# Gate and up products of the first shared group, moved into the last bodies of both attentions

## The chip, the cores and the metric

One Trainium2 chip, one core of it. The metric is device time of one launch in microseconds (us): the median of the runs of one kernel. Engines are named as in the profile: PE is TensorE's matmul and PEld its weight load, DVE is VectorE, ACT is ScalarE, POOL is GpSimd, SP is SyncE, which only issues DMAs here.

## The reference, cut to what matters

Two layers, each a gated cross attention and then a mixture of experts with one expert that all tokens share. `x` is 16 blocks of 112 tokens of 256 features; everything is float32.

```python
# layer 0; layer 1 has another attention, F = 512 and two routed experts per token
x = x + tanh(g_xattn[0]) * xattn(layernorm(x), ctx, mask)
h = layernorm(x)                                   # 16 blocks of 112 x 256
shared = (silu(h @ ws1) * (h @ ws3)) @ ws2         # ws1, ws3: 256 x 704, ws2: 704 x 256
routed = for each token: the expert with the highest router score, scaled by its sigmoid
x = x + tanh(g_ffn[0]) * (shared + routed)
```

## The kernel before

**Stages.** For each layer the five engines run the same four stages, each engine through its own program and kept together by semaphores alone: `attention(l)`, the dispatch of tokens to experts (DVE `dispatch`, with two small steps on PE, `ranks` and `table`), the shared expert `shared(l)`, and the routed experts `routed(l)` over tiles of 128 tokens that POOL gathers with indirect DMAs.

**Attention** is a software pipeline over 16 blocks (`NB = 16`). `loop(body)` runs bodies i = -4 to 20. Body i handles the scores and softmax of block i, the context product of block i-1 (PE L955), its projection for block i-2 (L946), which DVE adds into `x` (L1345 in layer 0, L1348 and L1352 in layer 1), then statistics and the root for the layernorm of `x` (up to DVE L1275), the normalised rows of block i-4 (ACT L713), and for block i-5 the turning of these rows on PE (L915), ACT's copy of the turned rows into `xnT` (L670) with the store of the rows to `xn_rows` just ahead of it (L668, a DMA on ACT's queue), the router scores (PE L968) and ACT's copy of them (L726). So in bodies 16 to 20, the drain, ever fewer blocks are left: PE has L915, L946, L955 and L968 in body 16, no L955 from 17 on, and from 18 on only L915 and L968.

**Shared expert.** `GT = 4` blocks make a group of `GN = 448` tokens. `F` is cut into chunks of 128 features: `FC` is 6 in layer 0 (the last chunk has 64) and 4 in layer 1. `group(g)` on PE does, for each chunk, the gate and the up product (L1060, 8 instructions) into banks that alternate, and one chunk later the product back to 256 features (`back`, L1043), which adds up over the chunks in banks 4 to 7. ACT makes silu of the gate (L760) and, in groups 0 and 1, copies the up half out (L765); POOL multiplies the two (L1698). In group 0 of layer 0 ACT also issues the loads of experts 4, 5 and 6 (`load_expert`, four DMAs each, L428 to L436) after chunks 1, 3 and 5.

**Order around the change.** Every engine does its instructions in program order. PE goes through bodies up to 20, then `shared(l)`: group 0 (with `ranks`, L1008 and L1009, after its second chunk), group 1, `table` (L1016), further groups (4 in layer 0; 3 in layer 1, whose last group runs at the kernel's end), then `routed`. POOL makes the constants of the dispatch (`iota`, L1704 to L1712) when attention has ended, and only then the products of group 0. DVE's `dispatch` waits for the constants, for the attention's end and, in the middle, for `ranks`; it ends with the tables that `table` multiplies. After it come `results(0)`, the four additions of group 0 into `x` (L1560), for which PE's first `back` of group 1 waits, since it writes the same banks.

Of the kernel before, what the change touches and what calls it, by code (L numbers as in the profile page):

```python
# [33 lines left out]
LOADS = ({3: 0, 6: 1, 9: 2, 12: 3}, {0: 0, 2: 1, 5: 2, 7: 3, 9: 4, 11: 5, 13: 6, 15: 7})  # L34
ROOT = ((0.703952253, 0.703952253 * 2.38924456), (0.5 * (1.0 + 3.2e-7), 1.5 * (1.0 + 3.2e-7)))
# [99 lines left out]
def flamingo(nc, x, ctx, mask, g_xattn, g_ffn, ln_t_g, ln_t_b, ln_a_g, ln_a_b, Wq, bq, Wk, bk, Wv, bv, ln_p_g,  # L135
# [8 lines left out]
    with stack:  # L144
# [77 lines left out]
        for l in LAYERS:  # L222
# [85 lines left out]
            if l.n == 0:  # L308
# [4 lines left out]
                m.silu_s = Arena((KT, 0, 1024)).take(2, GN)  # L313
            else:
# [4 lines left out]
                m.silu_s = far.take(2, GN)  # L319
# [25 lines left out]
            if l.n == 0:  # L345
                rar = Arena((R, 0, 2688), (R, 3072, 5888))
                m.g = [R[:, 2688:2944], R[:, 5888:6144], R[:, 6144:6400], KT[:, 1024:1280]]
# [11 lines left out]
            m.shared_in = one_layer("f", "shared_in", l)  # L359
            m.iota_done = one_layer("f", "iota_done", l)  # L360
# [103 lines left out]
        def load_shared(eng, l):  # L464
# [6 lines left out]
            if l.n == 0:  # L471
# [3 lines left out]
                          ).then_inc(m.shared_in.sem, 16)  # L475
            if full < l.FC:
                eng.dma_start(m.ws_back[0:l.rows(full), full], b_w[full * P:l.F]).then_inc(m.shared_in.sem, 16)
# [132 lines left out]
        def _(act):  # L610
# [37 lines left out]
            def attention(l):  # L648
                a = A[l.n]

                def body(i, u):
# [77 lines left out]
                    if has(b):  # L729
# [10 lines left out]
                        ins.then_inc(a.q_ready.sem, 1)  # L740
                loop(body)

# [7 lines left out]
            def shared(l, late=False):  # L750
                a, m = A[l.n], B[l.n]

                def group(g):
                    for c in range(l.FC):
# [5 lines left out]
                        nc.scalar.activation(m.silu_s[0:r, c % 2], ps[0:r, c % 2, 0:GN], ACT.Silu  # L760
                                             ).then_inc(m.silu_ready.sem, 1)
                        if g < 2 or late:
# [3 lines left out]
                        if l.n == 0 and g == 0 and c in (1, 3, 5):  # L766
                            load_expert(act, l, 4 * (4 + c // 2), m.weights_in)
# [6 lines left out]
                group(0)  # L774
# [51 lines left out]
        def _(pe):  # L826
# [62 lines left out]
            def attention(l):  # L889
                a = A[l.n]  # L890

                def body(i, u):
# [101 lines left out]
                    if has(b):  # L994
# [6 lines left out]
                        ins.then_inc(a.pT_done.sem, 1)  # L1001
                loop(body)

            def ranks(l):
# [3 lines left out]
                mm(ps[0:T, 4, 0:NB * E], before[0:T], sel, start=True, stop=True)  # L1008
                mm(ps[0:T, 5, 0:NB * E], ones[0:T, 0:T], sel, start=True, stop=True).then_inc(m.disp_pe.sem, 1)  # L1009
# [9 lines left out]
            def shared(l, late=False):  # L1019
# [8 lines left out]
                else:  # L1028
# [3 lines left out]
                    pe.wait_ge(m.shared_in.sem, m.shared_in.at(16 * DMAS[l.n]))  # L1032
                    pe.wait_ge(a.xnT_ready.sem, a.xnT_ready.at(NB))

                def back(g, c):
                    pe.wait_ge(m.mid_ready.sem, m.mid_ready.at(g * l.FC + c + 1))
                    if c == 0 and isinstance(g, int) and g == 0:
                        pe.wait_ge(m.ranks_read.sem, m.ranks_read.at(2))
                    elif c == 0:
# [8 lines left out]
                def group(g):  # L1048
                    for c in range(l.FC):
                        n = g * l.FC + c  # L1050
                        r = l.rows(c)
                        for half, up_bank, free, done in ((0, c % 2, m.silu_ready, m.gate_done),
# [3 lines left out]
                            if g == 2 and c == 0 and half == 1:  # L1056
                                pe.wait_ge(m.tab_read.sem, m.tab_read.at(1))
                            pe.nop(nofuse=True)
# [4 lines left out]
                        if isinstance(g, int) and g == 0 and c == 1:  # L1063
                            ranks(l)
# [3 lines left out]
                if not late:  # L1068
                    for g in range(l.early):
# [77 lines left out]
        def _(dve):  # L1147
# [216 lines left out]

            def dispatch(l):
# [55 lines left out]
                v_.tensor_copy(tot, ps[0:T, 5, 0:NB * E].rearrange("p (b e) -> p b e", b=NB)  # L1421
                               ).then_inc(m.ranks_read.sem, 1)
                v_.tensor_copy(m.rank[0:T], ps[0:T, 4, 0:NB * E].rearrange("p (b e) -> p b e", b=NB)  # L1423
# [7 lines left out]
                while d < NB:  # L1431
# [5 lines left out]
                    d *= 2  # L1437

# [102 lines left out]
            def shared(l, late=False):  # L1541
                m = B[l.n]
                tanh_f = tanh_g[0:T, 2 + l.n:3 + l.n]

                def middles(g):
                    for c in range(l.FC):
# [6 lines left out]
                        v_.tensor_tensor(m.midT_s[0:r, c], m.silu_s[0:r, c % 2], ps[0:r, 2 + c % 2, 0:GN], ALU.mult  # L1553
                                         ).then_inc(m.mid_ready.sem, 1)

                def results(g):
                    dve.wait_ge(m.shared_done.sem, m.shared_done.at(g + 1))
                    for j in range(GT):
                        xt = tile_of(xs, g * GT + j)
# [228 lines left out]
```

## Time and profile before

| | |
|---|---|
| median of 3 runs | 921.67 us (920.12 to 923.67) |
| profiled execution, its own time | 920.95 us |
| its span, first to last instruction | 919.1 us |
| busy share of the span | PE 93%, PEld 65%, DVE 40%, ACT 32%, POOL 19% |
| mean granted TensorE clock | 0.966 of full speed |
| chain that ended last | PE 72% of the span, DVE 7%, issue 3%, ACT 1% |

The profiled execution took 920.95 us by its own clock and spans 919.1 us between its first and last instruction; the 1.85 us around the span lie outside of what the profile shows. A share of busy time is a mean over all stages; the change touches two short stretches, from 133 to 190 us and from 588 to 660 us of the span, and they are read by themselves.

### The profile page before, as it was taken

What the parts mean: (1) busy time and instruction counts of PE and PEld (TensorE: products, weight loads), DVE (VectorE), ACT (ScalarE), POOL (GpSimd) and SP (SyncE); (2) the same over time, 40 slices, a digit from 0 to 9 for tenths busy, and PEclk for the clock granted to TensorE, in tenths of its full rate; (3) what the DMA queues carried; (4) which work ended last, traced back from release to release, by engine and by line L of the source; (5) the groups of instructions that cost most, each with busy time, mean ns of one, the idle gap of its engine ahead of it and who ended that gap; (6) DMA issues with size and microseconds to landing.
All of it is one profiled execution on the core that took longest, in us unless ns stands there. A gap on an engine that the chain in (4) does not pass through costs nothing.

```text
span 919.1 us, 12849 instructions
## 1 busy us (share of the span) xinstructions
PE 852.5 (93%) x3908; PEld 597.3 (65%) x3908; DVE 371.6 (40%) x1361; ACT 293.4 (32%) x693; POOL 175.7 (19%) x202
## 2 busy tenths in 40 slices
PE   7999995999998999999959999889989999999994
PEld 6787883556555676676647888745746666666652
DVE  4799986411112222222246766765111111111117
ACT  2778762231111222222214555423012222222220
POOL 4111100222000222221121010012202333333221
PEclk9999995999999999999979999979899999999998
DMA  7466560522001101102055464400001111111126
GB/s 199 101 195 190 175 197 21 189 94 106 13 0 41 35 24 35 35 28 81 18 136 192 150 222 143 165 11 1 24 6 35 46 47 47 46 46 46 41 63 200
DMA packets 49162, 79.12 MB, mean 86 GB/s; under 512 B 5734, under 2 KB 31852, under 8 KB 49100
## 3 DMA queue, kind: packets, MB, share of 16 engines
q1 hardware_dynamic: 21552, 31.42, 11.8%
q10 hardware_dynamic: 21644, 31.40, 10.3%
q0 software_dynamic: 5904, 15.50, 5.7%
q8 instruction: 36, 0.59, 0.3%
q14 instruction: 26, 0.21, 0.1%
HBM read 65.43 MB, written 12.87 MB: 85 GB/s over the span
## 4 chain that ended last, share of the span: by engine, by line
PE 72%; DVE 7%; issue 3%; DMA 1%; ACT 1%; SPq 0%; DVEq 0%; POOL 0%; ACTq 0%; POOLq 0%
PE ps L1109 24%; PE ps L1124 13%; PE ps L1060 11%; PE ps L1043 6%; PE ps L1132 4%; PE ps L903 2%; PE ps L980 2%; PE ps L955 2%; PE ps L986 1%; PE ps L1093 1%; PE ps L1016 1%; DMA work<-returned 1%; PE ps L933 1%; PE ps L946 1%; DVE x_stream L1632 1%
## 5 line engine op out<-in xcount | busy, mean ns | idle before, releaser
L1109 PE MATMUL ps<-expert_weights,work 128*128 x616 | 232.3, 526 | 1.0 <-issue 0.9
L1109 PEld LDWEIGHTS ps<-expert_weights,work 128*128 128x128 f32 x616 | 114.0, 192 | 85.0 <-issue 54.4
L1124 PE MATMUL ps<-expert_weights,work 128*128 x532 | 128.2, 383 | 1.6 <-ACT work L806 1.6
L1124 PEld LDWEIGHTS ps<-expert_weights,work 128*128 128x128 f32 x532 | 99.1, 190 | 39.3 <-issue 25.3
L1739 POOL DMA_INDIRECT returned<-work,ints x56 | 55.2, 986 | 280.3 <-PE ps L1093 227.8
L806 ACT COPY work<-ps 128x512 f32<-128x512 f32 x56 | 32.8, 586 | 211.5 <-PE ps L1132 211.5
L1060 PE MATMUL ps<-xn_turned,work 128*128 128x448 f32 (+1 forms) x192 | 78.6, 557 | 0.4 <-ACT fixed L726 0.4
L1600 DVE TENSOR_TENSOR work<-work,ps 128x512 f32<-128x512 f32 x35 | 24.1, 688 | 134.5 <-PE ps L1109 134.5
L1730 POOL DMA_INDIRECT work<-xn_rows,ints x51 | 49.6, 972 | 106.0 <-PE ps L1093 72.9
L1597 DVE SCALAR_TENSOR_TENSOR work<-ps,work 128x352 f32<-128x352 f32 x42 | 24.5, 584 | 87.6 <-ACT work L799 66.9
L1687 POOL TENSOR_TENSOR x_stream<-x_stream,layer_constants 112x256 f32<-112x256 f32 x32 | 25.0, 780 | 182.2 <-DVE expert_weights L1282 171.0
L1060 PEld LDWEIGHTS ps<-xn_turned,work 128*128 128x128 f32 (+1 forms) x192 | 35.2, 187 | 34.3 <-issue 33.5
L1585 DVE COPY work<-ps 128x256 f32<-128x256 f32 x56 | 23.8, 425 | 82.1 <-PE ps L1124 82.1
L1060 PE MATMUL ps<-xn_turned,expert_weights 128*128 128x448 f32 x128 | 53.8, 571 | 1.2 <-DVE work L1585 0.8
L1043 PE MATMUL ps<-work 128*112 128x256 f32 (+1 forms) x192 | 45.9, 383 | 0.7 <-DVE expert_weights L1423 0.7
L1043 PEld LDWEIGHTS ps<-work 128*112 128x112 f32 (+1 forms) x192 | 33.1, 176 | 16.6 <-issue 10.1
L1132 PE MATMUL ps<-fixed,work 128*128 128x128 f32 (+1 forms) x266 | 39.4, 277 | 1.6 <-DVE work L1600 0.9
L1060 PEld LDWEIGHTS ps<-xn_turned,expert_weights 128*128 128x128 f32 x128 | 25.6, 202 | 23.5 <-issue 22.9
L1132 PEld LDWEIGHTS ps<-fixed,work 128*128 128x128 f32 (+1 forms) x266 | 30.2, 138 | 13.0 <-issue 6.6
L760 ACT ACTIVATE layer_constants<-ps 128x448 f32<-128x448 f32 (+1 forms) x24 | 13.0, 543 | 79.3 <-PE ps L1060 79.3
L986 PE MATMUL ps<-expert_weights,layer_constants 128*128 128x112 f32 x256 | 36.5, 288 | 1.5 <-ACT expert_weights L661 1.5
L799 ACT ACTIVATE work<-ps 128x512 f32<-128x512 f32 x35 | 20.9, 597 | 50.5 <-PE ps L1109 50.5
(284 smaller groups left out, 1251.1 us busy)
## 6 DMA issues: line engine op xcount, KB each, us to landing
expert_weights<-in_L_ffn_W_dram ACTq DMA_DIRECT2D x24, 512.0 KB, 4.6
work<-in_ctx_dram SPq DMA_DIRECT2D x32, 336.0 KB
expert_weights<-in_L_ffn_w_eDF_dram ACTq DMA_DIRECT2D x14, 704.0 KB, 5.0
expert_weights<-in_L_ffn_w_eFD_dram ACTq DMA_DIRECT2D x7, 640.0 KB, 6.9
xn_rows<-expert_weights ACTq DMA_DIRECT2D x32, 112.0 KB, 2.0
work<-returned SPq DMA_DIRECT2D x16, 224.0 KB, 3.4
expert_weights<-mask_rows SPq DMA_DIRECT2D x16, 164.1 KB, 3.6
work<-returned SPq DMA_DIRECT2D x16, 112.0 KB, 3.1
```

What stands on the lines that cost most here:

```text
L806: nc.scalar.copy(m.midT[:, 0:C1], ps[:, 5, :].rearrange("p (c t) -> p c t", c=C1)).then_inc(m.midT_a.sem, 1)
L986: ins = mm(ps[:, 3, h * T:(h + 1) * T], w[:, k, h * P:(h + 1) * P], a.tT[:, k], start=(k == 0), stop=(k == KD - 1))
L1043: ins = mm(ps[0:T, 4 + j, 0:D], m.midT_s[0:r, c, j * T:(j + 1) * T], m.ws_back[0:r, c], start=(c == 0), stop=(c == l.FC - 1))
L1060: ins = mm(ps[0:r, up_bank, 0:GN], m.ws_gu[:, half, k, c * P:c * P + r], xnT[:, k, bass.ds(g * GN, GN)], start=(k == 0), stop=(k == KD - 1))
L1109: ins = mm(ps[:, 2 * half + h, 0:l.FH], m.gT[:, u % 2, k], w.rearrange("p a f -> p (a f)"), start=(k == 0), stop=(k == KD - 1))
L1124: ins = mm(ps[:, 7, 0:D], m.midT[0:r, c], w, start=(c == 0), stop=(c == l.FC - 1))
L1132: ins = nc.tensor.transpose(ps[0:r, 5 + c // C1, (c % C1) * P:(c % C1 + 1) * P], m.mid[:, c * P:c * P + r], ident)
L1597: v_.scalar_tensor_tensor(mid, ps[:, 2 + h, 0:l.FH], m.gslot[:, bass.ds(i, 1)], silu, ALU.mult, ALU.mult).then_inc(m.rmid_ready.sem, 1)
L1600: v_.tensor_tensor(mid, silu, ps[:, 2 + h, 0:l.FH], ALU.mult).then_inc(m.rmid_ready.sem, 1)
L1687: g_.tensor_tensor(tile_of(xs, b), tile_of(xs, b), offset[0:T], ALU.add).then_inc(a.xb_ready.sem, 1)
L1730: g_.indirect_dma_start(out=m.g[i % 4], out_offset=None, in_=rows, in_offset=bass.IndirectOffsetOnAxis(ap=slot_token[:, i:i + 1], axis=0)) ...
L1739: g_.indirect_dma_start(out=yg[l.n][:, :], out_offset=bass.IndirectOffsetOnAxis(ap=slot_dest[:, i:i + 1], axis=0), in_=m.yo[:, i % 2], in_ ...
```

## The change

In bodies 15 to 15 + FC - 1 of either attention (`DRAIN = NB - 1`), PE, ACT and POOL each get one chunk of group 0 at the end of the body: `first_chunk(l, c)` with the gate product into bank 0 and the up product into bank 1, ACT's silu and up copy (and, in layer 0, the expert loads after chunks 1, 3 and 5), POOL's product `middle`. `shared(l)` then only has the `back` products of group 0, with `ranks` after the third; `ranks` writes banks 2 and 3 instead of 4 and 5. DVE's `results` of group 0 moves into `dispatch`, behind the running sums. The weights to gate and up get a semaphore of their own, apart from the weights back (`back_in`), and some buffers another place. The arithmetic is the same.

```diff
+DRAIN = NB - 1
@@ buffers of layer 0
-                m.silu_s = Arena((KT, 0, 1024)).take(2, GN)
+                m.silu_s = [KT[:, 0:GN], R[:, 5888:5888 + GN]]
@@ ACT, attention
+                    if 0 <= i - DRAIN < l.FC:
+                        first_chunk(l, i - DRAIN)
                 loop(body)
+            def first_chunk(l, c):
+                m = B[l.n]
+                r = l.rows(c)
+                act.wait_ge(m.gate_done.sem, m.gate_done.at(c + 1))
+                if c > 1:
+                    act.wait_ge(m.mid_ready.sem, m.mid_ready.at(c - 1))
+                nc.scalar.activation(m.silu_s[c % 2][0:r], ps[0:r, 0, 0:GN], ACT.Silu).then_inc(m.silu_ready.sem, 1)
+                act.wait_ge(m.up_done.sem, m.up_done.at(c + 1))
+                nc.scalar.copy(m.midT_s[0:r, c], ps[0:r, 1, 0:GN]).then_inc(m.up_copied.sem, 1)
+                if l.n == 0 and c in (1, 3, 5):
+                    load_expert(act, l, 4 * (4 + c // 2), m.weights_in)
@@ ACT, shared
-                group(0)
                 gates(l)
@@ PE, attention
+                    if 0 <= i - DRAIN < l.FC:
+                        first_chunk(l, i - DRAIN)
                 loop(body)
+            def first_chunk(l, c):
+                a, m = A[l.n], B[l.n]
+                r = l.rows(c)
+                if c == 0:
+                    pe.wait_ge(m.shared_in.sem, m.shared_in.at(32))
+                    pe.wait_ge(a.kT_ready.sem, a.kT_ready.at(NB))
+                    pe.wait_ge(a.xnT_ready.sem, a.xnT_ready.at(GT))
+                else:
+                    pe.wait_ge(m.silu_ready.sem, m.silu_ready.at(c))
+                    pe.wait_ge(m.up_copied.sem, m.up_copied.at(c))
+                for half, done in ((0, m.gate_done), (1, m.up_done)):
+                    for k in range(KD):
+                        ins = mm(ps[0:r, half, 0:GN], m.ws_gu[:, half, k, c * P:c * P + r], xnT[:, k, 0:GN],
+                                 start=(k == 0), stop=(k == KD - 1))
+                    ins.then_inc(done.sem, 1)
@@ PE, shared
                 if not late:
-                    for g in range(l.early):
+                    for c in range(l.FC):
+                        back(0, c)
+                        if c == 2:
+                            ranks(l)
+                    for g in range(1, l.early):
                         group(g)
@@ DVE, dispatch, behind the running sums
+                results(l, 0)
@@ DVE, shared
-                results(0)
                 slots(l)
@@ POOL, attention
+                    if 0 <= i - DRAIN < l.FC:
+                        middle(l, 0, i - DRAIN, 0)
                 loop(body)
@@ POOL, dispatch
-                for g in range(2):
-                    shared_middles(l, g, g * l.FC)
+                for c in range(l.FC):
+                    middle(l, 1, c, l.FC)
```

How the instructions stand now, at the three places that matter. First PE in layer 0 before, from body 17 into `shared` (L915 turns rows, L946 is the projection, L968 the router, L1060 gate and up of two chunks, L1008 and L1009 `ranks`, L1043 `back`):

```order
L915 MATMUL ps<-fixed,expert_weights 128x112 x2
L946 MATMUL ps<-layer_constants,expert_weights 112x256 x2
L968 MATMUL ps<-fixed,xn_turned 112x8 x2
...
L1060 MATMUL ps<-xn_turned,work 128x448 x8
L1008 MATMUL ps<-expert_weights,fixed 112x128
L1009 MATMUL ps<-expert_weights,fixed 112x128
L1043 MATMUL ps<-work 112x256 x4
L1060 MATMUL ps<-xn_turned,work 128x448 x4
```

The same engine in the changed kernel, from the chunk at the end of body 16 to the one at the end of body 18, and then from the last chunk into `shared` (L930 is the old L915, L961 the old L946, L983 the old L968, L1033 a chunk, L1074 `back`, L1041 and L1042 `ranks`, L1096 group 1):

```order
L1033 MATMUL ps<-xn_turned,work 128x448 x4
L930 MATMUL ps<-fixed,expert_weights 128x112 x2
L961 MATMUL ps<-layer_constants,expert_weights 112x256 x2
L983 MATMUL ps<-fixed,xn_turned 112x8 x2
L1033 MATMUL ps<-xn_turned,work 128x448 x4
L930 MATMUL ps<-fixed,expert_weights 128x112 x2
L983 MATMUL ps<-fixed,xn_turned 112x8 x2
L1033 MATMUL ps<-xn_turned,work 128x448 x4
...
L1033 MATMUL ps<-xn_turned,work 64x448 x4
L1074 MATMUL ps<-work 112x256 x12
L1041 MATMUL ps<-expert_weights,fixed 112x128
L1042 MATMUL ps<-expert_weights,fixed 112x128
```

A chunk now stands between the router product of one body and the row turning of the next; all six (four in layer 1) stand ahead of `shared`, which begins with three `back` products and `ranks`.

Second, ACT in the changed kernel, layer 0, from the end of body 16 to the end of body 17 (L729 copies router scores, L755 is silu and L757 the up copy of a chunk, L431 to L439 the loads of an expert, L671 the store to `xn_rows`, L673 the copy into `xnT`, L716 the normalised rows):

```order
L729 ACTIVATE fixed<-ps 112x8
L755 ACTIVATE work<-ps 128x448
L757 COPY work<-ps 128x448
L431 DMA expert_weights<-in_L0_ffn_w1_eDF_dram 128x2x704
L431 DMA expert_weights<-in_L0_ffn_w3_eDF_dram 128x2x704
L434 DMA expert_weights<-in_L0_ffn_w2_eFD_dram 128x5x256
L439 DMA expert_weights<-in_L0_ffn_w2_eFD_dram 64x256
L671 DMA xn_rows0<-expert_weights 112x256
L673 COPY xn_turned<-ps 128x2x112
L716 ACTIVATE expert_weights<-x_stream,fixed 112x256
```

The four load issues stood behind all of attention; they now stand ahead of the store and the copy of the next body, after chunks 1 and 3 (those after chunk 5 are followed by no body).

Third, POOL in the changed kernel, layer 0, from the last product of a chunk to the dispatch constants (L1738 is `middle`, L1744 on the constants):

```order
L1738 TENSOR_TENSOR work<-layer_constants,work 128x448
L1738 TENSOR_TENSOR work<-work 64x448
L1744 IOTA expert_weights 128x8
L1745 IOTA expert_weights 128x14
L1746 IOTA expert_weights 128x21
```

Before, the constants came first and all products after them; now six products stand ahead of them in layer 0, four in layer 1.

## Rows read from the trace of the kernel before

**Rows 1.** Timeline, PE, layer 0: start us, us, engine, line, instruction, count, idle before.

```profile
133.48 0.58 PE L999 MATMUL ps<-fixed,expert_weights 112*125 112x112 f32 x3 [0.21 <-ACT expert_weights L685]
...
139.99 0.59 PE L915 MATMUL ps<-fixed,expert_weights 112*128 112x112 f32 x2 [1.89 <-ACT expert_weights L713]
...
154.05 0.89 PE L968 MATMUL ps<-fixed,xn_turned 128*112 128x8 f32 x4 [0.88 <-ACT xn_turned L670]
155.30 8.83 PE L1060 MATMUL ps<-xn_turned,work 128*128 128x448 f32 x16 [0.36 <-ACT fixed L726]
...
167.03 3.17 PE L1060 MATMUL ps<-xn_turned,work 128*128 128x448 f32 x8
170.04 1.89 PE L1043 MATMUL ps<-work 128*112 128x256 f32 x8
171.76 3.17 PE L1060 MATMUL ps<-xn_turned,work 128*128 128x448 f32 x8
...
188.33 6.28 PE L1060 MATMUL ps<-xn_turned,work 128*128 128x448 f32 x16
```

**Rows 2.** Windows, PE alone: stretch, its length, PE busy (instructions), granted clock, DMA share, GB/s.

```profile
138.00:140.00 2.00, 0.11 (x2) 1.00 0.00 0
140.00:142.00 2.00, 2.00 (x6) 0.51 0.22 61
```

**Rows 3.** Timeline, PE, layer 1: body 16, groups 0 and 1, table.

```profile
588.81 0.38 PE L915 MATMUL ps<-fixed,expert_weights 112*128 112x112 f32 x2 [0.30 <-ACT expert_weights L713]
589.03 1.03 PE L946 MATMUL ps<-layer_constants,expert_weights 128*112 128x256 f32 x4
...
591.22 0.47 PE L968 MATMUL ps<-fixed,xn_turned 128*112 128x8 f32 x4
...
603.82 8.15 PE L1060 MATMUL ps<-xn_turned,expert_weights 128*128 128x448 f32 x16 [0.36 <-ACT fixed L726]
...
626.50 6.18 PE L1060 MATMUL ps<-xn_turned,expert_weights 128*128 128x448 f32 x16
...
646.85 8.99 PE L1016 MATMUL ps<-work 112*128 112x35 f32 x64
```

**Rows 4.** Timeline, ACT and its DMA queue (ACTq), layer 0, group 0.

```profile
158.73 1.28 ACT L760 ACT_TABLE_LOAD   x1 [3.57 <-PE ps L1060]
...
164.18 0.92 ACTq L428 DMA_DIRECT2D expert_weights<-in_L_ffn_w_eDF_dram  x2
...
165.65 0.95 ACTq L436 DMA_DIRECT2D expert_weights<-in_L_ffn_w_eFD_dram  x1
```

**Rows 5.** Tile xn_rows, 60 to 160 us: its 16 stores' time from issue to landing.

```profile
DMA to landing us min/median/max: 1.8/1.9/8.4
```

**Rows 6.** Timeline, all engines, layer 0: first dispatch constant, and DVE's step that `ranks` awaits.

```profile
155.29 0.14 POOL L1704 IOTA expert_weights<- 128x8 int32 x1 [36.97 <-ACT fixed L726]
...
158.78 0.23 DVE L1407 COPY expert_weights<-expert_weights 112x128 f32<-112x128 f32 x1
```

**Rows 7.** Timeline, DVE and POOL, layer 1: last additions and root, dispatch, group 0 results.

```profile
594.05 0.21 DVE L1348 TENSOR_SCALAR fixed<-fixed 112x1 f32<-112x1 f32 x1
...
600.14 0.17 DVE L1275 SCALAR_TENSOR_TENSOR fixed<-fixed 128x5 f32<-128x5 f32 x1
...
604.72 0.17 DVE L1381 CAST work<-work 112x8 f32<-112x8 int32 x1 [4.42 <-POOL work L1712]
...
609.85 1.11 DVE L1410 TENSOR_TENSOR work<-work 112x128 f32<-112x128 f32 x1
...
625.95 4.42 DVE L1502 TENSOR_TENSOR work<-work 112x4096 f32<-112x4096 f32 x1
...
630.40 1.32 DVE L1511 TENSOR_TENSOR work<-work 112x1120 f32<-112x1120 f32 x1
630.67 2.05 POOL L1698 TENSOR_TENSOR expert_weights<-expert_weights 128x448 f32<-128x448 f32 x1 [6.04 <-ACT expert_weights L765]
631.65 1.65 DVE L1560 SCALAR_TENSOR_TENSOR x_stream<-ps,fixed,x_stream 112x256 f32<-112x256 f32 x4
```

More of the change, by code:

```diff
@@ L318, in flamingo @@
                 m.midT_s = far.take(l.FC, GN)
-                m.silu_s = far.take(2, GN)
+                silu2 = far.take(2, GN)
+                m.silu_s = [silu2[:, 0], silu2[:, 1]]
                 m.fin = R[:, 1024:3072].rearrange("p (a b c) -> p a b c", a=4, b=2)
@@ L1007, in ranks @@
                 sel = m.both[0:T].rearrange("p b e -> p (b e)")
-                mm(ps[0:T, 4, 0:NB * E], before[0:T], sel, start=True, stop=True)
-                mm(ps[0:T, 5, 0:NB * E], ones[0:T, 0:T], sel, start=True, stop=True).then_inc(m.disp_pe.sem, 1)
+                mm(ps[0:T, 2, 0:NB * E], before[0:T], sel, start=True, stop=True)
+                mm(ps[0:T, 3, 0:NB * E], ones[0:T, 0:T], sel, start=True, stop=True).then_inc(m.disp_pe.sem, 1)
             def table(l):
@@ L1057, in group @@
                                 pe.wait_ge(m.tab_read.sem, m.tab_read.at(1))
+                            if g == 1 and c == 0:
+                                pe.wait_ge(m.silu_ready.sem, m.silu_ready.at(n))
+                                pe.wait_ge(m.up_copied.sem, m.up_copied.at(n))
+                                if half:
+                                    pe.wait_ge(m.ranks_read.sem, m.ranks_read.at(2))
                             pe.nop(nofuse=True)
@@ L1062, in group @@
                             ins.then_inc(done.sem, 1)
-                        if isinstance(g, int) and g == 0 and c == 1:
-                            ranks(l)
                         if c:
@@ L1363, in attention, with results @@
                 loop(body)
+            def results(l, g):
+                m = B[l.n]
+                tanh_f = tanh_g[0:T, 2 + l.n:3 + l.n]
+                dve.wait_ge(m.shared_done.sem, m.shared_done.at(g + 1))
+                for j in range(GT):
+                    xt = tile_of(xs, g * GT + j)
+                    v_.scalar_tensor_tensor(xt, ps[0:T, 4 + j, 0:D], tanh_f, xt, ALU.mult, ALU.add
+                                            ).then_inc(m.shared_read.sem, 1)
             def dispatch(l):
@@ L1688, in body, with middle @@
                                          ).then_inc(a.xb_ready.sem, 1)
+                    if 0 <= i - DRAIN < l.FC:
+                        middle(l, 0, i - DRAIN, 0)
                 loop(body)
-            def shared_middles(l, g, copied):
+            def middle(l, g, c, copied):
                 m = B[l.n]
-                for c in range(l.FC):
-                    r = l.rows(c)
-                    pool.wait_ge(m.silu_ready.sem, m.silu_ready.at(g * l.FC + c + 1))
-                    pool.wait_ge(m.up_copied.sem, m.up_copied.at(copied + c + 1))
-                    g_.tensor_tensor(m.midT_s[0:r, c], m.silu_s[0:r, c % 2], m.midT_s[0:r, c], ALU.mult
-                                     ).then_inc(m.mid_ready.sem, 1)
+                r = l.rows(c)
+                pool.wait_ge(m.silu_ready.sem, m.silu_ready.at(g * l.FC + c + 1))
+                pool.wait_ge(m.up_copied.sem, m.up_copied.at(copied + c + 1))
+                g_.tensor_tensor(m.midT_s[0:r, c], m.silu_s[c % 2][0:r], m.midT_s[0:r, c], ALU.mult
+                                 ).then_inc(m.mid_ready.sem, 1)
             def dispatch(l):
@@ L1755, in _ @@
                 routed(l)
-            shared_middles(LAYERS[1], NB // GT - 1, 2 * LAYERS[1].FC)
+            for c in range(LAYERS[1].FC):
+                middle(LAYERS[1], NB // GT - 1, c, 2 * LAYERS[1].FC)
 _INS = ['x', 'ctx_1024', 'mask_BxS2_ik0', 'g_xattn', 'g_ffn', 'L0_xattn_ln_t_g', 'L0_xattn_ln_t_b',
```

38 lines of the change are left out of this document (14 added, 24 removed).

## The prediction

> **What bounds the kernel now.** I read the page's shares first, then PE's timeline where the change acts, then the windows for its clock, and last the timelines of ACT, POOL and DVE for what PE waits on. PE is busy nearly everywhere, with a hole at the end of either attention. [Rows 1] show it in layer 0: from body 16 on PE waits for ACT's normalised rows (1.89 us before 139.99), and inside a body 0.88 us between turning the rows and the router product, while ACT copies them. The same block of work costs PE more there too: at 138 to 140 us PE is busy 0.11 of 2 us, and behind that idle stretch the granted clock falls from 1.00 to 0.51, the lower of its two levels (1.2 GHz) [rows 2]. It has not recovered when group 0 begins: two chunks take 8.83 us at 155.30, and 6.28 us at 188.33 [rows 1]. So the hole costs idle time and then slow chunks, in both layers (8.15 and 6.18 us in layer 1 [rows 3]). Everything behind group 0 hangs on PE's order, so a microsecond taken out before group 1 is a microsecond off the end, as long as the dispatch tables are ready when PE wants them.
>
> **Prices at the full clock.** A chunk: 3.01 us from the start at 167.03 to the next at 170.04; its product back: 1.72, from 170.04 to 171.76 [rows 1]. What body 16 has besides: 588.81 to the end at 591.69, 2.88 [rows 3]. Body 17 up to the projection: 0.22 + 1.03 = 1.25. A body that only turns rows and routes: 0.38 + 0.88 of waiting for ACT + 0.47 = 1.73 [rows 1, 3].
>
> **Layer 0.** Removed from behind attention are six chunks; they go in the drain. I walk PE through it.
> - Chunk 0 follows the softmax's transposes, done at 133.48 + 0.58 = 134.06 [rows 1], and ends at 137.1. Body 16 takes 2.88, chunk 1 ends at 143.0. ACT's silu of chunk 0 now carries the table load of 1.28 us [rows 4]; body 16 covers it, and were that cover gone it would cost the 1.28 once.
> - Body 17: the projection is done at 144.2. The router product needs ACT's copy, and ACT now first issues four loads, from 164.18 to the end of the last at 166.60 in the trace, 2.42 us [rows 4]. So from 143.1 it is busy until 145.5, the copy is 0.88 later, the router product runs at 146.4 to 146.9: PE idles 2.2. Chunk 2 ends at 149.9.
> - Body 18: 1.73, chunk 3 ends at 154.6. Body 19: loads again, 154.75 to 157.2, router product at 158.05: PE idles 3.1. Chunk 4 ends at 161.5. Body 20: 1.73, chunk 5 ends at 166.3.
>
> So the drain ends at 166.3 instead of 155.3: 11.0 us longer, with 18.1 us of chunks in it. DVE's additions of block 15 wait for the projection in body 17 and come about 1 us later; behind them ACT is late anyway. The stores to `xn_rows` are now put behind the expert loads on ACT's queue; such a store lands after 1.9 us in the middle and 8.4 at worst [rows 5], and ACT reuses the buffer two bodies later, about 5 us after its issue: 0 to 3 us for ACT, in body 18, of which chunk 3 on PE hides all but about half a microsecond; I take 0 and keep 0.5 for the range.
>
> Behind the drain POOL has moved work ahead of the dispatch constants: chunk 5's up copy is done at about 167.0, POOL's product (1.0 without a block, the part of its 2.05 that lies behind DVE's step in [rows 7]) near 168.1, and only then come the constants. From them to the input of `ranks` it is 155.29 to 159.01, 3.7 us [rows 6], so 171.8. PE meanwhile does three products back, 5.2 us, to 171.5. `ranks` with its wait: under 1 us, 172.3. Three more products back: 177.5. Group 1 began at 188.33 before [rows 1]. **Gain 10.8 us.** The table in layer 0 comes 29 us later, behind group 1, and the dispatch has that much slack.
>
> **Layer 1.** Four chunks. PE is free 0.30 before 588.81, at 588.5 [rows 3]. Chunk 0 to 591.5, body 16 to 594.4, chunk 1 to 597.4, projection to 598.65 and router to 599.2 (no loads here), chunk 2 to 602.2, body 18 to 603.9, chunk 3 to 606.9, bodies 19 and 20 to 610.4, the scores' copy 0.36: 610.7. Before it was 603.82: 6.9 us longer for 12.0 us of chunks. DVE's addition at 594.05 waits for the projection, so it moves by 4.6 to 598.65, and its last root from 600.14 to 604.8 [rows 7]; ACT needs that in body 19, near 607, so DVE stays hidden, with 2 us to spare.
>
> Then the dispatch starts 0.9 us after attention's end as before (604.72 against 603.82), at 611.6. `ranks` needs DVE up to 609.85 and a short step, 5.4 us: 617.0. PE's three products back end at 615.9, so it waits 1.1. `ranks` to 617.5, one more back: group 1 at 619.2 instead of 626.50 [rows 3], 7.3 us earlier. Two things give some of this back. DVE's chain from its first step to the tables took 604.72 to 631.72, 27.0 us, and now has the four additions inside, 1.65 [rows 7]: tables at 640.25. PE needs 20.35 us for group 1 (626.50 to 646.85 [rows 3]) and is there at 639.6. And DVE's longest step, 4.42 us at 625.95, comes to lie at 634.5 to 638.9, where POOL multiplies the last chunk of group 1. The trace shows the two blocking each other: POOL's product at 630.67 took 2.05 us and ended 1.00 behind DVE's step (630.40 + 1.32) [rows 7]. The last product then ends near 640, PE's last product back near 641.8. `table` at 641.8 instead of 646.85: **gain 5.0 us** (between 3, if POOL is blocked for all of 4.42, and 7).
>
> **The clock.** The idle stretch of 3.1 us in body 19 of layer 0 is longer than the 1.89 behind which the clock fell [rows 1, 2]. I take one fall there, at the price of 8.83 - 6.28 = 2.55 [rows 1]; bounds: 0 and twice this. In layer 1 no stretch of that length is left, 0.
>
> **Sum:** 10.8 + 5.0 - 2.5 = 13.3 us off the profiled execution's 920.95 (span 919.1 and 1.85 around it). That is 907.6; the median of the runs shown stands 0.7 above the profiled one, so **908 us**.
>
> **Rivals.**
> - *The lower clock holds through both drains.* Each chunk is followed by a short wait and by small products. The trace speaks on both sides: the clock was still at 1.00 behind the wait of 0.21 us at 133.48 and fell behind the one of 1.89 [rows 1, 2]. Every chunk at 8.83 / 2 = 4.42 instead of 3.01 costs 1.41 x 10 = 14.1, against 10.8 + 5.0 without the fall; with router products of 0.89 instead of 0.47 [rows 1] nothing much is left: 920. [...] [Rows 2] show only the fall behind a hole with next to no work.
> - *ACT's loads and the clock cost nothing.* If the four issues overlap with what ACT does, 2.2 + 3.1 us of PE's idle time shrink by some 4.5, and no hole is left for a fall, 2.5: 901. Against it: the issues of [rows 4] follow each other without a gap.
> - *Slower: the drain is one chain, and the chunks are added to it whole.* Each body runs PE to ACT to PE and, up to 17, PE to DVE to ACT; if the next rows always become ready only after a chunk has been waited for, nothing is hidden. Layer 0's drain then ends at 155.3 + 6 x 3.01 + 2 x 2.42 + 1.28 = 179.5, and with 11.2 behind it (177.5 - 166.3) group 1 starts at 190.7, 2.4 late. Layer 1: 603.8 + 12.0 + 1.3 = 617.1, and with 31.1 (641.8 - 610.7) the table comes at 648.2, 1.4 late: 925.5. It decides where rows reach PE later than the chunk before them ends; against it, it is PE that waited for rows in the drain, 1.89 us at 139.99 [rows 1], so part of its time there is free.
>
> **How the numbers follow.** The forecast with its own bounds, 903 to 913: 0.56. Part of the chunks slow or blocking worse, 914 to 917: 0.10. Lower clock throughout, 920: 0.12. Nothing lost in ACT or the clock, 901: 0.15. Slower, 925.5: 0.07. A change of 0.5%, 4.6 us, is about what a measurement of this kernel tells from none: faster than 917.1 has 0.56 + 0.15 + 0.09 and a little of the 920 case, 0.82; within, 0.14; slower than 926.3, half of the last case, 0.04. The range leaves out most of the last two cases: 900 to 917.
>
> **What would show it.** Right: PE's chunks in the drain at about 3.1 us each, group 1 starting 10 us after chunk 5 ends; gaps of 2 to 3 us only behind ACT's loads in bodies 17 and 19; a window of clock 0.5 near body 19 at most. Wrong: chunks of 4.4 us, gaps behind ACT's normalised rows in bodies 18 to 20, `table` of layer 1 waiting for DVE by more than 2 us, or a drain longer by the whole of its chunks.

## The result and the profile after

The changed kernel took **918.24 us** (median of 20 runs, 908.27 to 922.08) beside 921.65 (20 runs, 918.38 to 925.68) for the kernel before: ratio 0.994, 95% interval 0.9918 to 0.9963. The ratio is estimated over the runs and says 0.6% faster; the two medians differ by 3.4 us, 0.4%. Forecast was 1.4%: 908 was too low by 10 us, and the range, up to 917, is missed by 1.2.

The profiled execution of it took 910.04 (span 908.3), one of its shortest: read alone, it would have confirmed the forecast. Below, it shows where work went; what a stage costs is taken from four profiles of the changed kernel and three of the one before.

Layer 0's drain on PE, in the timeline of the changed kernel (columns as in [rows 1]; L1033 is a chunk, L983 the router product, L1074 a product back, L1041 `ranks`, L1096 group 1):

```profile
133.84 3.19 PE L1033 MATMUL ps<-xn_turned,work 128*128 128x448 f32 x8
...
139.57 3.25 PE L1033 MATMUL ps<-xn_turned,work 128*128 128x448 f32 x8
...
146.42 0.53 PE L983 MATMUL ps<-fixed,xn_turned 128*112 128x8 f32 x4 [2.54 <-ACT xn_turned L673]
146.80 4.95 PE L1033 MATMUL ps<-xn_turned,work 128*128 128x448 f32 x8
...
152.85 0.53 PE L983 MATMUL ps<-fixed,xn_turned 128*112 128x8 f32 x4 [0.90 <-ACT xn_turned L673]
153.23 3.25 PE L1033 MATMUL ps<-xn_turned,work 128*128 128x448 f32 x8
...
160.03 0.53 PE L983 MATMUL ps<-fixed,xn_turned 128*112 128x8 f32 x4 [3.35 <-ACT xn_turned L673]
160.41 4.95 PE L1033 MATMUL ps<-xn_turned,work 128*128 128x448 f32 x8
...
175.69 0.47 PE L1041 MATMUL ps<-expert_weights,fixed 112*112 112x128 f32 x2 [0.19 <-DVE expert_weights L1453]
...
181.68 6.28 PE L1096 MATMUL ps<-xn_turned,work 128*128 128x448 f32 x16
```

The walk stands as forecast: chunk 0 at 133.84 (134.06), the router product of body 17 at 146.42 (146.4), PE's idle stretches 2.54 (2.2) and 3.35 (3.1), three products back, then `ranks` with a wait of 0.19. Against it stand chunks 2 and 4: 4.95 instead of 3.25. The windows of the same trace give the clock (columns as in [rows 2], but with PE, PEld, DVE, ACT and POOL ahead of the clock):

```profile
143.00:147.00 4.00, 1.46 (x10) 1.00 (x9) 2.47 (x7) 1.25 (x4) 1.13 (x1) 0.99 0.75 242
147.00:150.00 3.00, 3.00 (x5) 1.35 (x5) 2.59 (x13) 0.16 (x1) 0.00 (x0) 0.50 1.03 369
150.00:160.00 10.00, 5.78 (x21) 2.92 (x20) 3.10 (x13) 3.63 (x9) 2.26 (x2) 0.98 0.34 102
160.00:163.00 3.00, 2.97 (x8) 1.74 (x9) 0.00 (x0) 0.56 (x2) 0.00 (x0) 0.60 1.05 395
```

The clock was full through each hole and fell right behind it, twice: 0.50 is the lower of the two levels, 1.2 GHz. The forecast had one fall.

ACT and its queue in body 17, from the timeline, show what PE waited for (it answers to [rows 4]):

```profile
142.87 0.92 ACTq L431 DMA_DIRECT2D expert_weights<-in_L_ffn_w_eDF_dram  x2
143.81 0.49 ACTq L434 DMA_DIRECT2D expert_weights<-in_L_ffn_w_eFD_dram  x1
144.34 0.88 ACTq L439 DMA_DIRECT2D expert_weights<-in_L_ffn_w_eFD_dram  x1
145.26 0.63 ACTq L671 DMA_DIRECT2D xn_rows<-expert_weights  x1
145.93 0.34 ACT L673 COPY xn_turned<-ps 128x224 f32<-128x224 f32 x1 [2.54 <-issue]
```

The four issues take 2.35, the store behind them 0.63 (0.33 in body 18), then comes the copy that the router product needs.

Layer 1 on PE (answers to [rows 3]), and the block that was forecast between DVE and POOL (to [rows 7]), both from the timeline:

```profile
581.63 3.19 PE L1033 MATMUL ps<-xn_turned,expert_weights 128*128 128x448 f32 x8
...
596.78 3.25 PE L1033 MATMUL ps<-xn_turned,expert_weights 128*128 128x448 f32 x8
...
603.66 7.12 PE L1074 MATMUL ps<-expert_weights 128*112 128x256 f32 x24 [0.27 <-ACT fixed L729]
...
612.79 6.18 PE L1096 MATMUL ps<-xn_turned,expert_weights 128*128 128x448 f32 x16
...
632.33 1.98 PE L1074 MATMUL ps<-expert_weights 128*112 128x256 f32 x8 [2.17 <-POOL expert_weights L1738]
634.14 9.76 PE L1049 MATMUL ps<-work 112*128 112x35 f32 x64
643.71 8.74 PE L1096 MATMUL ps<-xn_turned,expert_weights 128*128 128x448 f32 x16
```

```profile
626.87 4.42 DVE L1549 TENSOR_TENSOR work<-work 112x4096 f32<-112x4096 f32 x1
...
629.14 3.13 POOL L1738 TENSOR_TENSOR expert_weights<-expert_weights 128x448 f32<-128x448 f32 x1 [3.60 <-ACT expert_weights L783]
```

All four chunks run at the full clock, but a fall came behind them, where the forecast had none. In bodies 19 and 20, which have no chunk, PE waits twice for 0.88 and runs only small products; from 600 to 604 it is busy for half of the time, and then the three products back take 7.12, which are 5.43 at the full clock (612.02 in the timeline of the profile at 920.56). The windows:

```profile
600.00:604.00 4.00, 1.98 (x15) 1.45 (x14) 0.00 (x0) 2.08 (x6) 1.13 (x1) 1.00 0.19 57
604.00:608.00 4.00, 4.00 (x12) 2.98 (x11) 2.75 (x11) 0.00 (x0) 0.84 (x6) 0.57 0.01 2
```

It cost next to nothing: without it PE waits 1.35 for DVE ahead of `ranks`. From the last scores of attention 1 (577.26 here, 583.97 before) to `table` it is 56.88 instead of 62.88. But `table` itself takes 9.76 instead of 8.99 [rows 3], and the first two chunks of group 2 8.74 instead of 7.84 (655.65 in the timeline of before), both at a lower clock for longer (0.68 on the window of 16 us from `table` on, 0.79 before): 1.67 given back.

### The profile page after: what moved, and what is told of

Read it like the earlier page. It is cut to its first block, busy times and chain, and to the rows that moved or that the text cites. A ratio compares the mean times of both kernels' runs of the same rounds, so it can differ in the third digit from the quotient of the medians.

```text
span 908.3 us, 12851 instructions
## 1 busy us (share of the span) xinstructions
PE 849.1 (93%) x3908; PEld 595.2 (66%) x3908; DVE 375.2 (41%) x1361; ACT 293.0 (32%) x693; POOL 176.1 (19%) x202
## 4 chain that ended last, share of the span: by engine, by line
PE 76%; DVE 3%; issue 2%; DMA 2%; ACT 2%; ACTq 1%; POOL 0%; SPq 0%; DVEq 0%; POOLq 0%
PE ps L1147 25%; PE ps L1162 13%; PE ps L1096 9%; PE ps L1074 6%; PE ps L1033 4%; PE ps L1170 4%; PE ps L918 2%; PE ps L970 2%; PE ps L995 2%; PE ps L1001 1%; PE ps L1049 1%; DMA work<-returned 1%; PE ps L1131 1%; PE ps L961 1%; PE ps L948 1%
## 5 line engine op out<-in xcount | busy, mean ns | idle before, releaser
L1770 POOL DMA_INDIRECT work<-xn_rows,ints x41 | 39.9, 972 | 104.6 <-PE ps L1131 73.8
L1096 PE MATMUL ps<-xn_turned,work 128*128 128x448 f32 (+1 forms) x144 | 57.0, 542 | 0.0
L1074 PE MATMUL ps<-work 128*112 128x256 f32 (+1 forms) x192 | 45.3, 382 | 0.0
L1074 PEld LDWEIGHTS ps<-work 128*112 128x112 f32 (+1 forms) x192 | 33.1, 176 | 14.8 <-issue 8.5
L1096 PEld LDWEIGHTS ps<-xn_turned,work 128*128 128x128 f32 (+1 forms) x144 | 25.6, 181 | 24.4 <-issue 23.9
L1096 PE MATMUL ps<-xn_turned,expert_weights 128*128 128x448 f32 x96 | 40.2, 569 | 0.8 <-DVE work L1624 0.8
L1001 PEld LDWEIGHTS ps<-expert_weights,layer_constants 128*128 128x128 f32 x256 | 34.4, 202 | 3.6 <-issue 1.6
L814 ACT ACTIVATE work<-ps,work 128x352 f32<-128x352 f32 x42 | 23.2, 553 | 33.9 <-PE ps L1147 33.9
```

Source lines behind the costliest of these rows:

```text
L814: nc.scalar.activation(m.silu[:, h * l.FH:(h + 1) * l.FH], ps[:, h, 0:l.FH], ACT.Silu, scale=scale).then_inc(m.rsilu_ready.sem, 1)
L1001: ins = mm(ps[:, 3, h * T:(h + 1) * T], w[:, k, h * P:(h + 1) * P], a.tT[:, k], start=(k == 0), stop=(k == KD - 1))
L1074: ins = mm(ps[0:T, 4 + j, 0:D], m.midT_s[0:r, c, j * T:(j + 1) * T], m.ws_back[0:r, c], start=(c == 0), stop=(c == l.FC - 1))
L1096: ins = mm(ps[0:r, up_bank, 0:GN], m.ws_gu[:, half, k, c * P:c * P + r], xnT[:, k, bass.ds(g * GN, GN)], start=(k == 0), stop=(k == KD - 1))
L1770: g_.indirect_dma_start(out=m.g[i % 4], out_offset=None, in_=rows, in_offset=bass.IndirectOffsetOnAxis(ap=slot_token[:, i:i + 1], axis=0)) ...
```

## The experiments

**What could be wrong.** Theory A: PE's two holes behind ACT's loads cost their length and, through the clock, more. Rivals: chunks beside short waits lower the clock anyway; the loads hurt as traffic; the profile shown was simply a lucky one.

**The changed kernel again** (no edit).

> The changed kernel as it is, for the spread of its executions and their granted clock. Theory 1 (in some executions PE's clock stays at the lower level through the drains, in others it falls for one short time at most): times between 908 and 922, long ones with a mean clock at or under 0.964, short ones at 0.968 to 0.975. Theory 2 (the chip the first runs fell on was disturbed): all within 3 us of each other, near 910.

Measured: 917.33 (12 runs, 910.40 to 923.21), ratio 0.9953 (0.9923 to 0.9983) to 920.89. The spread came back, against theory 2. Its profile, at 923.21, has the same waits (2.64 and 3.34), but chunk 2 took 6.10, so group 1 began 54.2 us behind attention 0's last scores instead of 52.6. Further on, two stretches that the change leaves alone were longer by 3 us each. The holes are constant, the clock is not; but it did not stay low through the drains, as theory 1 had it.

**The loads behind the drain.** In ACT's `first_chunk` and `shared`:

```diff
-                if l.n == 0 and c in (1, 3, 5):
-                    load_expert(act, l, 4 * (4 + c // 2), m.weights_in)
...
+                if l.n == 0:
+                    for e in range(4, 7):
+                        load_expert(act, l, 4 * e, m.weights_in)
                 gates(l)
```

> The loads of experts 4, 5 and 6 issued by ACT behind the drain of layer 0 instead of inside it; all else as in the changed kernel. Theory 1a (the two stalls of 2.5 and 3.4 us behind these loads are what lets the clock fall in layer 0): no stall over 1 us in bodies 17 and 19, about 5 us less there and up to 3.4 us of slow chunks less, 902 to 908 with little spread. Theory 1b (the spread arises in layer 1): 5 us off every execution, and the spread stays at 10 us or more.

Measured: **904.11** (6 runs, 901.00 to 912.17), ratio 0.9823 (0.9781 to 0.9866). In the timeline of PE both holes are gone and the chunks run at full speed (body 17's router product, chunk 2, body 19's router product, chunk 4, group 1):

```profile
143.21 0.53 PE L984 MATMUL ps<-fixed,xn_turned 128*112 128x8 f32 x4
143.59 3.25 PE L1034 MATMUL ps<-xn_turned,work 128*128 128x448 f32 x8
...
152.62 0.53 PE L984 MATMUL ps<-fixed,xn_turned 128*112 128x8 f32 x4 [0.88 <-ACT xn_turned L673]
153.01 3.25 PE L1034 MATMUL ps<-xn_turned,work 128*128 128x448 f32 x8
...
172.55 6.28 PE L1097 MATMUL ps<-xn_turned,work 128*128 128x448 f32 x16
```

Group 1 begins 44.15 behind the last scores (128.40) instead of 52.6 to 54.4. The window over bodies 17 to 20 has the clock at 1.00 through three waits of 0.88, which speaks against the first rival, as long as chunks of 3.25 stand between the waits:

```profile
141.00:161.00 20.00, 17.36 (x65) 8.97 (x63) 10.01 (x39) 8.07 (x20) 4.56 (x4) 1.00 0.08 23
```

Behind the drain the twelve issues take ACT 13.4 us, of which six products back, `ranks` and two chunks on PE hide all but 0.80. The stretch from the last scores to `table` takes 74.35 in this profile beside 81.73 to 83.51: 8.7 of the 14 us between the medians. The rest lies outside of it, and this profile, at 909.76 longer than the median, does not show where. The time is theory 1a's; the spread of 11 us is not.

**Each layer's part alone.** The chunks in one layer, the other as before:

```diff
-                    if 0 <= i - DRAIN < l.FC:
+                    if l.n in CHUNKED and 0 <= i - DRAIN < l.FC:
                         first_chunk(l, i - DRAIN)
...
```

> Chunks in the drain of layer 0 alone; layer 1 as before the change. Theory 1a: spread as wide as with both, from 914 to 922. Theory 1b: spread as before the change (about 4 us), 914 to 917, since layer 0 gave 6.6 us in the profiled execution.

> Chunks in the drain of layer 1 alone; layer 0 as before the change. Theory 1a: 915 to 918 with little spread, since layer 1 gave 4 to 6 us in the profiled execution. Theory 1b: spread of 10 us, 914 to 925.

Measured: layer 0 alone 921.61 (12 runs, 912.79 to 926.16), ratio 1.0006 (0.9976 to 1.0036): nothing clear of noise. Layer 1 alone 917.11 (12 runs, 914.50 to 925.01), ratio 0.9945 (0.9916 to 0.9974): 3.8 off. Layer 1 makes the gain, though in layer 0's own profile the stretch to `table` was 6.2 shorter than before (81.97 beside 88.1 to 88.3). The same profile shows where the 6.2 went: `table` to routed experts took 65.53, the routed experts 185.65 and the way to the first scores of attention 1 22.05, together 5.6 more than before (the table below). The wide spread comes with layer 0's chunks too: with layer 1's alone, eleven of the 12 runs lie from 914.50 to 919.20.

**Chunks ahead of the router product.** In bodies 16 to 20 of both layers (the expectation counts them as 17 to 21) PE's chunk and ACT's part of it move from the body's end to ahead of the router product; POOL's products stay where they were, and so do the loads, behind ACT's part:

```diff
+                    if 1 <= i - DRAIN < l.FC:
+                        first_chunk(l, i - DRAIN)
...
-                    if 0 <= i - DRAIN < l.FC:
-                        first_chunk(l, i - DRAIN)
+                    if i == DRAIN:
+                        first_chunk(l, 0)
```

> The changed kernel with chunks 1 to 5 issued ahead of the router product of bodies 17 to 21 (on PE and in ACT's and POOL's streams) instead of behind it; ACT's loads stay behind the chunks. Theory A (PE standing idle for ACT's loads, 2.5 and 3.3 us, makes the loss, by itself and by the clock that falls behind it): the chunk fills PE while ACT issues, PE's waits in the drain shrink to under 1 us, no low clock in layer 0's drain, time 903 to 909, near the kernel with the loads behind the drain (904.1). Rival B (the loads hurt in another way: as traffic on the DMA queues or by delaying ACT's copies whatever PE does): waits or a longer drain remain, 914 to 921. Rival C (any chunk beside short waits makes the clock fall): chunks of 4.4 to 5 us remain, 914 to 921.

Measured: 910.42 (6 runs, 908.35 to 914.89), ratio 0.9877 (0.9833 to 0.9922), just above theory A's bound. In body 17 PE's wait of 2.54 is gone, and chunk 2 took 3.17 (142.28 in the timeline of PE). In body 19 it did not work. The timeline of PE and of ACT:

```profile
151.13 0.38 PE L932 MATMUL ps<-fixed,expert_weights 112*128 112x112 f32 x2 [1.41 <-ACT expert_weights L716]
151.98 4.82 PE L1037 MATMUL ps<-xn_turned,work 128*128 128x448 f32 x8 [0.47 <-ACT work L759]
```

```profile
150.39 0.60 ACT L716 ACTIVATE expert_weights<-x_stream,fixed 112x256 f32<-112x256 f32 x1 [3.63 <-DMA xn_rows<-expert_weights]
```

ACT waits 3.63 for the store that it issued behind the first loads, because its next rows go into the buffer that the store reads. So a part of rival B holds too: the loads delay ACT by the store. A hole came back, and behind it one fall. A last wait of 2.53, for ACT behind the third group of loads, stands at the drain's end.

**Both edits.**

> Both edits: chunks ahead of the router product, and ACT's three groups of loads behind the drain. Theory A: little is left to hide once the loads are gone (PE's other waits in the drain are about 0.9 us each), so 900 to 904, equal to or up to 4 us below the kernel with the loads alone moved (904.1). Rival C: the order of chunk and router product sets the clock, not the loads: 3 us or more below 904.1, and e5 as fast as this one. If the router product is late and the next bodies wait for it: above 904.1.

Measured: 905.92 (6 runs, 901.14 to 907.01), ratio 0.9804 (0.9759 to 0.9850). That is no difference clear of noise from the loads alone moved (904.11): without the loads the order of chunk and router product matters little. In this profile the stretch to `table` took 72.58, 1.8 less.

**Control: the loads moved in the kernel before,** behind group 0's activations.

```diff
                 group(0)
+                if l.n == 0:
+                    for e in range(4, 7):
+                        load_expert(act, l, 4 * e, m.weights_in)
                 gates(l)
```

> The kernel before, with ACT's loads of experts 4 to 6 issued behind group 0's activations instead of between them; nothing else. Control for the gain of the same edit in the changed kernel (13 us). Theory A (the loads only cost what they stop in the drain): no change from before, 919 to 923, at most 2 us of gain because group 0 has PE work to cover ACT. Rival D (the loads are better later whatever the drain does, for example because they collide with other transfers): 908 to 916.

Measured: 935.75 (6 runs, 934.04 to 936.86), ratio 1.0146 (1.0103 to 1.0189). Neither theory saw this. The twelve issues take ACT's queue from 184.98 to 196.78, and there group 1 needs ACT. On PE's timeline:

```profile
201.93 3.62 PE L1044 MATMUL ps<-work 128*112 128x256 f32 x8 [6.92 <-POOL work L1699]
```

PE stands for 6.92, and the products behind take 3.62 instead of 1.89 [rows 1]. In all, the stretch to `table` took 97.18, 9.0 more than before, and the one from there to the routed experts 67.19, 3.4 more. So the edit is no gain by itself: the same issues cost 14 us here and save 14 in the changed kernel. What counts is whether PE has work that does not need ACT meanwhile.

**Work in the holes.** Six products with no use, ahead of the router product in bodies 17 and 19 of layer 0:

```diff
+                    if l.n == 0 and isinstance(i, int) and i - DRAIN in (2, 4):
...
+                        for j in range(6):
+                            mm(ps[0:P, 0, 0:GN], m.ws_gu[:, 0, 0, c * P:c * P + P], xnT[:, 0, 0:GN],
+                               start=True, stop=True)
```

> The changed kernel with six extra matmuls (448 columns, gate weights of the next chunk, into a PSUM bank that the chunk then overwrites; their result is not used) on PE ahead of the router product in bodies 17 and 19 of layer 0, where PE stands idle for ACT's loads. They keep PE at work for 6 x 0.38 = 2.3 us of the 2.5 and the 3.35, and change nothing on ACT, so the stall stays and only the clock can differ. Theory A1 (stall and clock both cost): chunks 2 and 4 take 3.2 instead of 4.95 to 6.10, group 1 starts 3.4 to 4.6 us earlier, 913 to 916. Theory A2 (the stall alone, the clock would have fallen somewhere anyway): chunks are quicker but the time returns later, 917 to 920. Rival (chunks beside small products lower the clock): chunks 2 and 4 still 4.9 or more, 918 to 921.

Measured: **912.32** (6 runs, 912.07 to 916.67), ratio 0.9913 (0.9887 to 0.9939). The expectation had one size wrong: a product is two instructions, so six take 4.7 us, not 2.3, more than the holes hold, and the router product of body 17 came 1.8 us later behind the last scores than without them. The time lies just under theory A1's range. PE's timeline and the clock in the windows of chunks 2 and 4:

```profile
143.47 4.67 PE L983 MATMUL ps<-xn_turned,work 128*128 128x448 f32 x12
147.98 0.47 PE L990 MATMUL ps<-fixed,xn_turned 128*112 128x8 f32 x4
148.31 3.25 PE L1040 MATMUL ps<-xn_turned,work 128*128 128x448 f32 x8
...
157.01 4.75 PE L983 MATMUL ps<-xn_turned,work 128*128 128x448 f32 x12 [0.52 <-ACT work L757]
161.59 0.47 PE L990 MATMUL ps<-fixed,xn_turned 128*112 128x8 f32 x4
161.91 3.25 PE L1040 MATMUL ps<-xn_turned,work 128*128 128x448 f32 x8
```

```profile
148.00:152.00 4.00, 3.75 (x15) 2.00 (x13) 3.35 (x17) 1.13 (x3) 0.00 (x0) 1.00 0.64 215
162.00:166.00 4.00, 3.36 (x11) 1.61 (x10) 0.00 (x0) 1.48 (x4) 0.12 (x1) 1.00 0.54 180
```

With 9.4 us of useless work group 1 begins 52.6 behind the last scores, as in the changed kernel's best profile and 1.5 to 1.7 before the other three. The edit adds work on PE alone, and the loads run beside these chunks as before (215 and 180 GB/s in the two windows), so it is not their traffic that lowers the clock: that the holes pull the clock down, and that this costs time in the drain, is shown. Of the 5.9 us between the medians (3.9 between the means, with the 12 further runs of the changed kernel) this is the smaller part; the rest lies in later stretches, where the clock also stayed up for longer in this profile than in most of the changed kernel's (the table below). The two ratios' intervals overlap (0.9887 to 0.9939, 0.9918 to 0.9963), so the size of the whole is not certain.

**Four more profiles,** two of the changed kernel (915.04 and 920.56) and two of the one before (918.50 and 922.05).

> The kernel before, as it is, once more for its profile. If the places where the clock falls are set by the kernel alone, its stages last as in the first profile, each within 0.5 us. If they vary from one execution to the next, stages that this change does not touch (start of layer 1's attention 19.0, table to routed experts 63.8 in layer 0) differ by 1 to 3 us, with the low stretches of the clock at other places.

> The changed kernel as it is, once more for its profile. If its spread (908 to 923) comes from where and how long the clock falls, a profile near 910 has two low stretches of 3.4 us in layer 0's drain, one near 918 to 922 longer ones there, and 3 us more at attention 1's start or ahead of the routed experts; waits for ACT of 2.5 and 3.35 us in both. If it comes from something else, the waits differ.

> As the run before it: the changed kernel's profile once more, with the same two expectations.

> The kernel before, for a third profile. By the reading that executions differ in where the clock falls: the stages that the change does not touch last as in one of the profiles so far (table to routed experts 63.8 or 67.2, start of attention 1 19.0 or 22.1), layer 0's drain to its table 88.1 to 88.4, the whole between 917.5 and 930.

Lengths of stretches on PE, each from one row's start to the next one's (last scores product of attention 0, `table`, first product of the routed experts, its end, first and last scores of attention 1, `table`, routed, end):

| stretch | before, 3 profiles | changed, 4 profiles | mean difference |
|---|---|---|---|
| last scores 0 to `table` (drain, groups 0 and 1) | 88.11 to 88.33 | 81.73, 83.33, 83.51, 83.44 | -5.2 |
| `table` to routed, layer 0 | 63.84 | 63.85, 67.17, 67.16, 67.17 | +2.5 |
| routed, layer 0 | 184.83 to 184.90 | 184.89, 185.60, 185.50, 185.59 | +0.5 |
| to first scores of attention 1 | 18.91 to 19.01 | 18.97, 22.05, 19.23, 22.04 | +1.6 |
| last scores 1 to `table` | 62.82 to 62.88 | 56.88, 58.49, 56.88, 58.48 | -5.2 |
| `table` to routed, layer 1 | 31.36 | 33.03, 32.98, 33.03, 32.99 | +1.65 |
| the rest | | | +0.9 |

The kernel before repeats each of these within 0.22 in its three profiles (its runs of 925 to 930 us have none); the changed one has two lengths in several. The mean spans, 915.5 and 918.6, differ by 3.2, as the medians do (3.4). Half of the rest lies ahead of layer 0's drain, where PE's work is the same in both kernels, and is no more than the spread of executions there. Where the 3.3 at layer 0's `table` lies, the timelines of the changed kernel's first profile and of the one at 915.04 show:

```profile
210.82 3.77 PE L1049 MATMUL ps<-expert_weights 112*128 112x42 f32 x32
214.42 6.26 PE L1096 MATMUL ps<-xn_turned,work 128*128 128x448 f32 x16
```

```profile
212.02 5.41 PE L1049 MATMUL ps<-expert_weights 112*128 112x42 f32 x32
217.22 7.97 PE L1096 MATMUL ps<-xn_turned,work 128*128 128x448 f32 x16
```

1.64 in the small products of `table`, 1.71 in the chunks behind; the windows of the latter give the clock as 0.69 and 0.77:

```profile
212.00:217.00 5.00, 5.00 (x32) 4.99 (x32) 0.00 (x0) 0.00 (x0) 0.00 (x0) 0.69 0.00 0
217.00:225.00 8.00, 8.00 (x19) 4.13 (x19) 2.81 (x9) 1.09 (x2) 3.96 (x4) 0.77 0.70 255
```

At the start of attention 1 it is the same: the first bodies' products run at the lower clock for longer. The second L995, in the changed kernel's first profile and in the one at 920.56:

```profile
476.73 1.09 PE L995 MATMUL ps<-layer_constants,expert_weights 128*112 128x256 f32 x4 [0.48 <-issue]
```

```profile
483.25 2.02 PE L995 MATMUL ps<-layer_constants,expert_weights 128*112 128x256 f32 x4 [0.48 <-issue]
```

In layer 1 the two lengths to `table`, 56.88 and 58.48, differ by a fall behind PE's wait for POOL, in the profile at 920.56:

```profile
640.60 3.67 PE L1074 MATMUL ps<-expert_weights 128*112 128x256 f32 x8 [2.17 <-POOL expert_weights L1738]
```

The same products take 1.98 behind the same wait in the first profile.

## Why the prediction was wrong

- **Layer 0's drain without the clock: right but for 1.1 us.** Holes of 2.54 and 3.35 for 2.2 and 3.1 (0.7 more on the mean of four profiles), three products back ahead of `ranks`, 11.6 us from chunk 5's end to group 1 for 11.2. Of the first hole 0.3 is the store, whose issue takes 0.63 behind the loads instead of 0.33; the forecast priced its landing alone. The landing cost PE nothing here, as taken, and 1.41 once the order changed.
- **Layer 1: the time is right, in part by luck.** It gained 5.2 us on the mean of four profiles for 5.0. Group 1 came 7.0 earlier for 7.3, and the block of POOL by DVE is there (a product of 3.13 and a wait of 2.17 on PE) but costs less than the 2.3 taken: two profiles gained 6.0. In the other two the clock fell behind that wait, and they gained 4.4. The forecast had no fall in layer 1.
- **The clock: the step that failed.** "I take one fall there, at the price of 8.83 - 6.28 = 2.55 [rows 1]; bounds: 0 and twice this. In layer 1 no stretch of that length is left, 0." In layer 0's drain there were two falls, behind both holes, and they cost 3.4 (two chunks at 4.95 for 3.25) to 5.0 (chunk 2 at 6.22 and its router product at 0.89 for 0.53), which is within the bounds. Layer 0's stretch so gained 5.2 instead of 10.8 - 2.55 = 8.25: 2.0 of the difference is the clock, 1.1 the holes and what follows chunk 5. The larger part is what the sum has no term for: the price was asked of the edited stretches alone, and 7.2 us more went in stretches that the change does not touch (the +2.5, +0.5, +1.6, +1.65 and +0.9 of the table), most of it at the small products of either `table`, in the chunks behind them and at the start of attention 1. Forecast: -8.25 - 5.0 = -13.3; measured, between the mean spans: -5.2 - 5.2 + 7.2 = -3.2.
- **Why those untouched stretches lose is only partly shown.** The rows show that the clock is lower in them. In layer 0, all eight other profiles with chunks in that layer lost 1.7 to 3.4 between `table` and routed, as did the control with the loads moved in the kernel before; the three of before and the one with layer 1 alone lost nothing. In layer 1 it does not vary with the execution: that stretch took 31.4 in all five profiles without chunks in layer 1 and 33.0 in all nine with them. The buffers that the change moved are not the cause: the kernels with one layer's chunks alone have them too, and the other layer's stretch lost nothing in either. Why a shift of the work ahead of `table` changes what the clock does in it was not tried and stays open.
- **The rivals.** *Lower clock through both drains* (920) came near the time, by another way: chunks 0, 1, 3 and 5 of layer 0 and all four of layer 1 ran at the full clock. The Trainium skill, TensorE: Matmul & The Clock Gate, section HAM oscillation — how this bites in real kernels, tells of a kernel in which bursts of matmuls alternate with waits for DMA that are longer than the bursts, and every burst starts at the lower clock; this trace agrees behind holes of 2.5 and 3.4 us, though the chunks there are about as long as the holes. Single waits of 0.9 between chunks lowered nothing (the clock stood at 1.00 over 20 us), so a short wait alone is not enough; but the clock did fall behind two such waits with only small products around them, at 604 in layer 1. *ACT's loads and the clock cost nothing* (901) needs the loads out of the drain, and with them out 904 was measured. *One chain* (925.5) is refuted by layer 1, where group 1 came 7.0 earlier.
- **The bookkeeping.** The sum was made against one execution. That was harmless for before; for the changed kernel, whose executions differ by 14 us, the forecast is that of a lucky one: its best was 908.27.

## What to carry to other kernels

When work is put into a drain, look at what each engine's queue holds between two steps of the chain: with the DMA issues on ACT's queue in layer 0's drain the chunks there gained nothing (921.6 for 920.9), and with the issues moved to where PE has work that needs no ACT the kernel took 14 us less. Price a hole on TensorE by its length plus slower products behind it, once for each hole, and expect the clock to move in stretches far behind; then read several profiles of both kernels, stage by stage, before any single one is believed. The best version here is the changed kernel with the loads behind the drain, 904.1 against 921.

## What the runs showed of the hardware

- PE was busy for all of the 5 us of `table` (32 small products, each with its weight load) in the profile at 915.04, and for all of the 7 us before it at a clock of 1.00; the clock fell in it nevertheless, to 0.69 on the window: idle time is not the only thing that lowers it.
- Work of no use cost nothing where PE stood idle: with 9.4 us of useless products in two holes the chunks behind took 3.25 instead of 4.95 and more, and the kernel 912.3 (6 runs) beside 918.2 (20 runs). That it is faster is likely, not certain, since the intervals of the two ratios overlap.
- A DMA issue behind other issues on ACT's queue was slower: the store took 0.59 to 0.63 behind the loads and 0.33 without, and twelve loads in a row took 13.4 us where three groups of four apart took 2.3 to 2.5 each.
